# Building the edge counts of a graph kernel: batches of six cut at run time, or a fixed number of chunks for each destination tile

## The chip, the cores and the metric

The kernel runs on one core of one Trainium2 chip. The metric is device time in microseconds (us) of that core from the first to the last instruction and what lies around them; three runs of the kernel before gave 725.31 us in the median (723.9 to 727.74). A core has a matrix engine (TensorE, in profiles PE for its matmuls and PEld for its weight loads), a vector engine (VectorE, DVE), a scalar engine (ScalarE, ACT), GpSimd (POOL) and a queue that issues DMAs (SP). Each runs its own instruction stream, and streams meet through semaphores.

## The reference

Inputs are node features x (3125 x 128), 100,000 edges (src, dst) sorted by dst, one of 9 types for each edge, and weights. Two graph layers follow one another, each with a residual and a layer norm:

```python
# layer 0: messages summed per destination, then a GRU cell
msg = h[src] @ W_msg.T + b_msg + edge_embed[edge_type]
messages = segment_sum(msg, dst, 3125)
x = layernorm(x + gru_cell(messages, x, W_ih, W_hh, b_ih, b_hh))
# layer 1: two SAGE layers with a mean over the neighbours
neigh = segment_sum(h[src], dst, n) / max(degree, 1)
h = relu(h @ w_self1 + neigh @ w_neigh1 + b1); ... second layer the same way
x = layernorm(x + result)
```

All sums over edges are linear, so the kernel first counts, for each destination and source, how many edges run between them (a 3125 x 3125 matrix of small numbers), and for each destination how many edges of each type it has. Each aggregation is then a dense matmul with that matrix. Destinations are drawn with a density that falls from the first node to the last; the host only reverses and reorders rows.

## The kernel before

Nodes are taken in reverse order, so that the thin end of the destinations comes first. The counting stage works through 50 destination tiles (`SUBS`): 48 of 64 destinations and two of 32 and 21. Edges lie in 782 columns of 128 (chunks); a chunk's 128 edges stand on the 128 partitions.

For a chunk two matrices are made and multiplied on TensorE. `D` (128 edges x 128) is a one-hot of the edge's row in the destination tile, where one bit of the source chooses between two halves of 64; it is a compare of `dst_key` with `row_key` (`dst_one_hots`, L701). `S` (128 edges x 169) has 160 columns for the source: 5 high parts times 32 low parts, with a weight that packs further bits of the source into the digits of a float, and behind them 9 columns for the type. The 32 low columns are a compare on VectorE (`low_one_hots`, L708, into a buffer `low`), the 5 high parts are made on GpSimd (`high_rows`, L517, into a ring `high` of four batches), their product on VectorE (`src_products`, L716) gives the 160 columns, and the type columns are an outer product of two small tables on GpSimd (`type_rows`, L525, into `S[..., SPAN:ROW]`). TensorE adds `D.T @ S` of all chunks of a tile up in one PSUM bank (`one_pass`, L1037).

Chunks come in 131 batches of six, counted through the whole edge list. A tile's first and last batch are read at run time: `sub_entry` loads a word of the table `entries`, which a chain of small VectorE operations (L648 to L656) makes out of the number of chunks that end above each tile's border. A batch in which one tile ends and the next begins is multiplied twice, the second time with the one-hots of the new tile in `D_again`. Each batch is worked in two halves of three chunks (`V`); there is one `S` and one `D` of six chunks, so VectorE may write a half when TensorE has read that half of the batch before (`halves_done`). VectorE, GpSimd and ScalarE run these batches in loops with registers, and addresses in `dst_key`, `low_key`, `high`, `low` and `typ_part` are worked out of the batch number at each turn. TensorE has `LEAST[s]` batches of each tile written out and the rest in a loop.

When a tile is counted, TensorE closes the bank with a matmul of zeros (L1056), ScalarE copies it out (`packed_out`, L1447, L1448), TensorE turns it (`turn_sub`, L1014, L1015; issued in the tile after the next, behind its first batch), ScalarE copies a pair of turned tiles (`packedT_in`, L1453), VectorE takes digits out of it by shift and mask (`take_digits`, four of L695 for a pair of tiles, at the start of every second tile), and ScalarE stores them as bf16 columns of `AT` (`store_digits`, L1478). `row_keys` (L506) on GpSimd makes the compare row of each tile.

Between the batches TensorE has pieces of other work: matmuls of x with finished columns of `AT` (`early_matmuls`, L996), as many for each tile as `EARLY_PLAN` says and cut into pieces by the tile's batches. VectorE splits x into bf16 parts at the second and third tile (`x_rest` L767, `x_low` L773). Behind the last tile come the GRU, the SAGE layers and the last norm; they need the whole matrix.

If the counted edges don't add up to 100,000, a flag sends all engines into a general path that works edge by edge.

Of the kernel before, what the change touches and what calls it, by code (L numbers as in the profile page):

```python
# [18 lines left out]

N, E, F, H2, NTYPE = 3125, 100000, 128, 256, 9  # L20
P = 128
# [4 lines left out]
CHUNKS = -(-E // P)  # L26
FULL = E // P
TAIL = E - FULL * P
U = 6
V = U // 2  # L30
# [6 lines left out]
LEAST_RUNS = ((0, 34, 1), (34, 42, 2), (42, 45, 3), (45, 46, 4), (46, 47, 5), (47, 48, 7), (48, 49, 5), (49, 50, 9))  # L37
LEAST = tuple(n for lo, hi, n in LEAST_RUNS for _ in range(lo, hi))
BATCHES = -(-CHUNKS // U)
assert BATCHES < 1 << 10 and sum(LEAST) < BATCHES and len(LEAST) == SUBS  # L40
DIVIDE = -(-(1 << 16) // U)
assert all(n * DIVIDE >> 16 == n // U for n in range(CHUNKS + U)) and (CHUNKS + U) * DIVIDE < 1 << 24
CP = CHUNKS + 3 * U
assert (BATCHES + 2) * U <= CP
# [3 lines left out]
ROW = WIDE + -WIDE % 4  # L48
# [22 lines left out]
LAST_DIGITS = 5  # L71
assert 1 < LAST_DIGITS <= LEAST[SUBS - 1]
# [3 lines left out]
def graph_kernel(nc, x, xT, dst_c, dst_t, src_c, src_t, typ_c, typ_t, wmsgT, bmsg, embed, wihT, whhT,  # L76
# [33 lines left out]
    A_at, B_at, W_at = region(part_bytes), region(part_bytes), region((HIGHS + 3 + 4) * CP * 2)  # L110
# [3 lines left out]
    packedT = place(r, "packedT", [P, 2 * P], i32)  # L114
# [4 lines left out]
    high = place(r, "high", [P, HIGH_RING * U, HIGHS, 2], bf16)  # L119
    low_key = place(r, "low_key", [P, CP, 2], u16)  # L120
# [18 lines left out]
    typ_key, typ_four, typ_one = (place(r, n, [P, CP], u16) for n in ("typ_key", "typ_four", "typ_one"))  # L139
    thr = place(r, "thr", [SUBS, 1], fp32)  # L140
    tcol = place(r, "tcol", [SUBS, 1], fp32)
    at_i = place(r, "at_i", [1, SUBS + 1], i32)
    spans, plain, least, words, extra = (place(r, n, [1, SUBS], fp32) for n in ("spans", "plain", "least", "words", "extra"))
# [6 lines left out]
    typ_part = place(r, "typ_part", [P, 3 + 4, CP], bf16)  # L150
# [38 lines left out]
    entries = place(r, "entries", [1, SUBS], i32)  # L189
# [4 lines left out]
    low_of = place(r, "low_of", [P, LOW], u16)  # L194
# [28 lines left out]
    with ctx:  # L223
# [18 lines left out]
        def sub_entry(eng, s):  # L242

            entry = eng.value_load(entries[0:1, ds(s, 1)], min_val=0, max_val=(1 << 20) - 1)
            first = (entry & 1023).with_bounds(min_val=0, max_val=BATCHES)
            more = (entry >> 10).with_bounds(min_val=1, max_val=BATCHES)
            return first, more
# [8 lines left out]

        def first_chunk(b):
            return b * U if isinstance(b, int) else (b * U).with_bounds(min_val=0, max_val=CP - U)

        def high_slot(b, n=0):  # L260
            return ((b & (HIGH_RING - 1)) * U + n).with_bounds(min_val=0, max_val=(HIGH_RING - 1) * U + n)

        def low_slot(b, n=0):

            return (b & (RING - 1)) * U + n if isinstance(b, int) else ((b & (RING - 1)) * U + n).with_bounds(min_val=n, max_val=(RING - 1) * U + n)

        def halves_before(b, s, h):

            return 2 * b + 2 * s + (h - 1)
# [72 lines left out]
        def _(sp):  # L342
# [14 lines left out]
            sp.wait_ge(sem("edges_placed"), 1)  # L357
# [116 lines left out]
        def _(pool):  # L474
# [9 lines left out]
            g.iota(low_of[:, :], pattern=[[1, LOW]], base=KEY_EXP, channel_multiplier=0, allow_small_or_imprecise_dtypes=True)  # L484
            g.iota(thr[:, :], pattern=[[SUB, 1]], base=N - 1, channel_multiplier=-SUB, allow_small_or_imprecise_dtypes=True)
            for lo, hi, n in LEAST_RUNS:
                g.memset(least[:, lo:hi], n)
                g.iota(plain[:, lo:hi], pattern=[[n, hi - lo]], base=1024 * n + sum(LEAST[:lo]), channel_multiplier=0,
                       allow_small_or_imprecise_dtypes=True)
            g.memset(at_i[:, SUBS:SUBS + 1], BATCHES - 1)  # L490
# [14 lines left out]
            def row_keys(s, par, last=0):  # L505
                g.tensor_tensor(row_key[:, par, :].bitcast(i32), rows_of[:, last, :].bitcast(i32),  # L506
                                sub_off[:, ds(s, 1), :].rearrange("p a b -> p (a b)").bitcast(i32).to_broadcast([P, P // 2]), ALU.add).then_inc(sem("row_key_set"), 1)

            row_keys(0, 0)
            row_keys(1, 1)  # L510
            g.memset(xp[:, TILES - 1, :, :], 0.0).then_inc(sem("xp_zeroed"), 1)

            def high_rows(b):

                c0 = first_chunk(b)
                shape = [P, U, HIGHS, 2]
                g.tensor_tensor(high[:, ds(high_slot(b), U), :, :] if not isinstance(b, int) else high[:, b * U:b * U + U, :, :],  # L517
                                is_high[:, :, ds(c0, U)].rearrange("p a c -> p c a").unsqueeze(3).to_broadcast(shape),
                                src_w[:, ds(c0, U)].bitcast(bf16).unsqueeze(2).unsqueeze(3).to_broadcast(shape), ALU.mult).then_inc(sem("high_set"), 1)

            def type_rows(b, h):

                shape, rows = [P, V, 3, 4], slice(h * V, h * V + V)
                of = typ_part[:, :, ds(first_chunk(b) + h * V, V)].rearrange("p k c -> p c k")
                g.tensor_tensor(S[:, rows, SPAN:ROW].rearrange("p c (k l) -> p c k l", k=3), of[:, :, 0:3].unsqueeze(3).to_broadcast(shape),  # L525
                                of[:, :, 3:7].unsqueeze(2).to_broadcast(shape), ALU.mult).then_inc(sem("types_placed"), 1)

            pool.wait_ge(sem("keys_set"), 1)
            high_rows(0)
            type_rows(0, 0)  # L530
            type_rows(0, 1)
            high_rows(1)
# [4 lines left out]
            pool.wait_ge(sem("high_set"), 2)  # L537
            pool.wait_ge(sem("types_placed"), 2)
# [8 lines left out]
            def sub_rows(s, next_par, next_last=0):  # L547

                first, more = sub_entry(pool, s)
                if next_par is not None:  # L550
                    pool.wait_ge(sem("D_set"), first * 2)
                    row_keys(s + 1, next_par, next_last)
                with pool.Fori(1, more + 1) as i:
                    b = first + i
                    for h in range(2):
                        pool.wait_ge(sem("halves_done"), halves_before(b, s, h))
                        type_rows(b, h)
                    high_rows(b + 1)
                return first + more

            sub_rows(0, None)
            with pool.Fori(0, (MAIN_SUBS - 2) // 2) as u:
                sub_rows(2 * u + 1, 0)
                sub_rows(2 * u + 2, 1)
            sub_rows(MAIN_SUBS - 1, 0, 1)
            sub_rows(MAIN_SUBS, 1, 1)
            final = sub_rows(MAIN_SUBS + 1, None)
            pool.wait_ge(sem("high_set"), final + 2)
            settle(pool, "edges_placed")
# [62 lines left out]
        def _(dve):  # L632
# [15 lines left out]
            then(v.tensor_scalar(at_i[:, 0:SUBS], PS[0:1, 6, 0:SUBS], float(CHUNKS - 1), float(DIVIDE), ALU.min, ALU.mult))  # L648
            then(v.tensor_scalar(at_i[:, 0:SUBS], at_i[:, 0:SUBS], 16, None, ALU.logical_shift_right))
            then(v.tensor_tensor(spans[:, 0:SUBS], at_i[:, 1:SUBS + 1], at_i[:, 0:SUBS], ALU.subtract))  # L650
            v.tensor_tensor(extra[:, 0:SUBS], spans[:, 0:SUBS], least[:, 0:SUBS], ALU.subtract)
            then(v.scalar_tensor_tensor(out=words[:, 0:SUBS], in0=spans[:, 0:SUBS], scalar=1024.0, in1=at_i[:, 0:SUBS], op0=ALU.mult, op1=ALU.add))
            then(v.tensor_reduce(narrow[:, 0:1], extra[:, 0:SUBS], AX.X, ALU.min))
            v.tensor_tensor(extra[:, 0:SUBS], words[:, 0:SUBS], plain[:, 0:SUBS], ALU.subtract)
            then(v.tensor_scalar(narrow[:, 1:2], narrow[:, 0:1], 0.0, None, ALU.is_ge))
            v.scalar_tensor_tensor(out=entries[:, 0:SUBS], in0=extra[:, 0:SUBS], scalar=narrow[:, 1:2], in1=plain[:, 0:SUBS], op0=ALU.mult, op1=ALU.add).then_inc(sem("entries_set"), 1)  # L656
# [78 lines left out]
            def sub_edges(s, entry, between=lambda: None):  # L735
# [7 lines left out]
                if s == 0:  # L743
# [4 lines left out]
                    for h in range(2):  # L748
                        src_products(0, h)
# [968 lines left out]
```

## Time and profile before

| what | value |
|---|---|
| median of three runs | 725.31 us |
| profiled execution, its time | 726.23 us |
| its span (first to last instruction) | 724.5 us |
| mean granted TensorE clock | 0.95 |
| PE, busy in the span | 581.9 us (80%) |
| DVE | 398.0 us (55%) |
| POOL | 212.3 us (29%) |
| ACT | 199.1 us (27%) |
| counting stage, first to last pass on TensorE | 18.5 to 369.8 us |

The 40 slices of the page read as follows: each digit is the busy share of one slice of 18.1 us in tenths, so the first twenty belong to the counting stage.

```profile
PE   0377867667677677777788988989999999999995
DVE  6877787776777777888751357651010101244334
POOL 4844444444454454554520012230111012000000
```

### The profile page before, as it was taken

The numbers are of one execution on the slowest core, as the hardware profiler recorded it, in microseconds if no ns is written. First come the engines' busy times: TensorE is split into PE (matmuls) and PEld (weight loads), VectorE is DVE, ScalarE is ACT, GpSimd is POOL, SyncE is SP. The second block draws the span as 40 slices with busy tenths as digits, with TensorE's granted clock in tenths as the row PEclk, the third lists the DMA queues.
The fourth block names the chain that finished last, engine by engine and source line by source line (L and its number), as shares of the span: only waits on it lengthen the run. The fifth ranks groups of instructions, "written<-read, shape, count | busy, mean of one in ns | idle before, by whom it ended". The sixth has DMA issues, their size and how long they took to land.

```text
span 724.5 us, 15473 instructions
## 1 busy us (share of the span) xinstructions
PE 581.9 (80%) x3246; PEld 314.3 (43%) x3284; DVE 398.0 (55%) x1141; ACT 199.1 (27%) x414; POOL 212.3 (29%) x520
## 2 busy tenths in 40 slices
PE   0377867667677677777788988989999999999995
PEld 0244434334333334333443443534555547566662
DVE  6877787776777777888751357651010101244334
ACT  3255554443333222101211245631121112000000
POOL 4844444444454454554520012230111012000000
PEclk9999999998999998997998999999999999999998
DMA  5000000000000000000002012010111012212200
GB/s 168 1 1 1 0 1 1 1 0 1 1 1 0 1 1 0 1 1 1 2 5 82 14 30 59 17 46 16 45 45 44 0 44 61 63 49 68 59 18 16
DMA packets 29479, 17.53 MB, mean 24 GB/s; under 512 B 1846, under 2 KB 28228, under 8 KB 29430
## 3 DMA queue, kind: packets, MB, share of 16 engines
q1 hardware_dynamic: 29430, 16.90, 8.0%
q8 instruction: 28, 0.46, 0.3%
q14 instruction: 21, 0.17, 0.1%
HBM read 10.45 MB, written 6.44 MB: 23 GB/s over the span
## 4 chain that ended last, share of the span: by engine, by line
PE 50%; DVE 18%; issue 15%; DVEq 13%; ACT 2%; POOL 0%; DMA 0%; SPq 0%; POOLq 0%; ACTq 0%
PE PS L1416 11%; PE PS L1143 9%; PE PS L996 6%; DVEq L716 5%; PE PS L1037 5%; DVE S L716 4%; PE PS L1327 3%; DVE D L701 3%; DVEq L701 2%; DVEq L708 2%; DVE low L708 2%; PE PS L1380 2%; PE PS L1204 2%; DVEq L759 2%; DVE digits L695 1%
## 5 line engine op out<-in xcount | busy, mean ns | idle before, releaser
L1037 PE MATMUL PS<-S,D 128*128 128x169 bf16 x780 | 114.2, 263 | 98.6 <-DVE S L716 88.1
L525 POOL TENSOR_TENSOR S<-typ_part 128x36 bf16 (+1 forms) x262 | 94.0, 365 | 138.4 <-PE PS L1037 136.2
L1037 PEld LDWEIGHTS PS<-S,D 128*128 128x128 bf16 x780 | 56.9, 105 | 178.0 <-DVE S L716 174.7
L701 DVE TENSOR_TENSOR D<-row_key,dst_key 128x384 bf16<-128x384 bf16 x260 | 103.2, 397 | 44.2 <-PE PS L1037 37.2
L716 DVE TENSOR_TENSOR S<-high,low 128x480 bf16 (+1 forms) x262 | 109.8, 419 | 24.7 <-issue 23.9
L996 PE MATMUL PS<-AT,xp 128*128 128x512 bf16 x352 | 115.4, 425 | 1.7 <-issue 0.7
L1416 PE MATMUL PS<-xp,AT 128*128 128x384 bf16 (+1 forms) x525 | 85.6, 326 | 0.0
L1478 ACT ACTIVATE AT<-digits 128x3072 uint8 (+2 forms) x25 | 67.8, 2713 | 21.6 <-DVE digits L695 21.6
L1143 PE MATMUL PS<-AT,x1p 128*128 (+2 forms) x367 | 67.8, 341 | 1.6 <-DVE slot L919 1.2
L1416 PEld LDWEIGHTS PS<-xp,AT 128*128 (+2 forms) x525 | 51.5, 98 | 33.9 <-issue 0.3
L517 POOL TENSOR_TENSOR high<-is_high,src_w (+1 forms) x132 | 54.2, 410 | 10.5 <-DVE typ_part L674 9.2
L1447 ACT ACTIVATE packed<-PS 128x160 f32<-128x160 f32 x48 | 14.4, 300 | 146.0 <-PE PS L1056 146.0
L1037 PE MATMUL PS<-S,D_again 128*128 128x169 bf16 x300 | 41.8, 294 | 14.3 <-DVE S L716 12.6
L1143 PEld LDWEIGHTS PS<-AT,x1p 128*128 128x128 bf16 x375 | 31.7, 98 | 36.0 <-issue 2.0
L1037 PEld LDWEIGHTS PS<-S,D_again 128*128 128x128 bf16 x300 | 32.1, 121 | 28.7 <-DVE D_again L701 12.8
L996 PEld LDWEIGHTS PS<-AT,xp 128*128 128x128 bf16 x375 | 34.7, 106 | 13.3 <-issue 4.9
L951 DVE TENSOR_REDUCE slot<-PS 128x512 f32<-128x1536 f32 (+1 forms) x7 | 11.1, 1585 | 53.4 <-PE PS L1416 46.0
L604 POOL TENSOR_TENSOR slot<-slot,xp 128x512 f32<-128x512 f32 (+1 forms) x7 | 7.3, 1050 | 112.5 <-ACT xp L1559 112.5
L506 POOL TENSOR_TENSOR row_key<-rows_of,sub_off 128x64 int32<-128x64 int32 x50 | 26.6, 532 | 39.4 <-DVE D L701 25.9
L604 POOL TENSOR_TENSOR slot<-slot,x1p 128x512 f32<-128x512 f32 (+1 forms) x7 | 9.1, 1301 | 96.6 <-ACT x1p L1559 96.6
L708 DVE TENSOR_TENSOR low<-low_of,low_key 128x192 bf16 (+1 forms) x132 | 36.8, 279 | 0.6 <-issue 0.3
L1551 ACT ACTIVATE sd<-meanvar,eps 128x4 f32<-128x4 f32 (+2 forms) x14 | 4.2, 297 | 99.7 <-DVE meanvar L886 99.6
(188 smaller groups left out, 675.2 us busy)
## 6 DMA issues: line engine op xcount, KB each, us to landing
slot<-x_rows SPq DMA_DIRECT2D x12, 256.0 KB, 2.9
xstage<-x SPq DMA_DIRECT2D x6, 256.0 KB, 5.4
x_rows<-slot SPq DMA_DIRECT2D x6, 256.0 KB, 2.2
y_rows<-slot SPq DMA_DIRECT2D x6, 256.0 KB, 2.2
res_rows<-slot SPq DMA_DIRECT2D x6, 256.0 KB, 2.2
slot<-res_rows SPq DMA_DIRECT2D x6, 256.0 KB, 2.8
out_rows<-slot SPq DMA_DIRECT2D x6, 256.0 KB, 2.2
slot<-xT SPq DMA_DIRECT2D x3, 256.0 KB, 2.7
```

What stands on the lines that cost most here:

```text
L506: g.tensor_tensor(row_key[:, par, :].bitcast(i32), rows_of[:, last, :].bitcast(i32), sub_off[:, ds(s, 1), :].rearrange("p a b -> p (a b)") ...
L517: g.tensor_tensor(high[:, ds(high_slot(b), U), :, :] if not isinstance(b, int) else high[:, b * U:b * U + U, :, :], is_high[:, :, ds(c0, U ...
L525: g.tensor_tensor(S[:, rows, SPAN:ROW].rearrange("p c (k l) -> p c k l", k=3), of[:, :, 0:3].unsqueeze(3).to_broadcast(shape), of[:, :, 3: ...
L701: v.tensor_tensor(ring.rearrange("p u (a b) -> p u a b", b=2), row_key[:, par, :].bitcast(bf16).rearrange("p (a b) -> p a b", b=2).unsquee ...
L708: v.tensor_tensor(low[:, ds(low_slot(b), U), :].rearrange("p u (a b) -> p u a b", b=2), low_of[:, :].bitcast(bf16).rearrange("p (a b) -> p ...
L716: v.tensor_tensor(S[:, rows, 0:SPAN].rearrange("p u (g a b) -> p u g a b", g=HIGHS, b=2), factors.unsqueeze(3).to_broadcast(shape), low[:, ...
L996: ins = mm(PS[:, EARLY_BANKS[q], :], xp[:, j, s, :], AT[:, j, q * 512:q * 512 + 512], start=(j == 0 and s == 0), stop=(j == TILES - 1 and ...
L1037: ins = mm(PS[:, count_bank(s), 0:WIDE], ring[:, u, :], S[:, u, 0:WIDE], start=opens and u == 0, stop=False)
L1143: ins = mm(PS[:, 0, 0:w], parts[:, j, s, :], AT[:, j, ds(q * 512, w)], start=(j == 0 and s == 0), stop=(j == TILES - 1 and s == PARTS - 1))
L1327: ins = mm(PS[0:rows, bank, at:at + 2 * F], hid[a][:, n * P:n * P + rows], w2[:, a, :, :].rearrange("k w m -> k (w m)"), start=(a == 0), s ...
L1416: ins = mm(PS[0:rows, 4 * par + n, 0:PARTS * F], AT[:, j, ds(q * 512 + n * P, rows)], xp[:, j, :, :].rearrange("p s f -> p (s f)"), start= ...
L1478: a.activation(to, of, ACT.Copy, accum_out=count[:, ds(u, 1), 0:1].rearrange("p a b -> p (a b)")).then_inc(sem("digits_stored"), 1)
```

## The change

The number of chunks of a destination tile is no longer read from the data. `WINDOWS` holds for each tile a fixed number of chunks, worked out of the density of the destinations with a margin of 3.5 standard deviations (10 for the first tile, 68 for the last, 912 in all); only where the window starts is read at run time (`starts`, one clamp of the counted table). A window is cut into pieces of five to eight chunks (`PIECES`; 137 batches in all, two for each of the first 33 tiles, nine for the last). Every batch of every tile is written out in the code of each engine, `S` and `D` have two whole slots of eight chunks each, chosen when the code is written, and a batch belongs to one tile, so `D_again` is gone. Only the chunk number in `dst_key`, `one_key`, `is_high` and `src_w` is still a register.

The type columns and the 32 low columns are made by one compare (`one_hots`) straight into `S`, which now has 160 + 16 + 32 columns in a chunk's row; the matmul still reads the first 169. `type_rows` and the buffer `low` go, `src_products` reads its low factor out of `S` itself. The matmul of zeros goes, the last matmul of a tile closes the bank. GpSimd may be four batches ahead of VectorE's products.

```diff
-U = 6
-V = U // 2
+U = 8
...
+COUNTS = tuple(-(-n // U) for n in WINDOWS)
+PIECES = tuple(tuple(WINDOWS[s] * i // COUNTS[s] for i in range(COUNTS[s] + 1)) for s in range(SUBS))
+FIRST = tuple(sum(COUNTS[:s]) for s in range(SUBS + 1))
...
+TYPES = 16
+ONE_HOTS = TYPES + LOW
+ROW = SPAN + ONE_HOTS
...
-    S = place(r, "S", [P, U, ROW], bf16)
-    D = place(r, "D", [P, U, P], bf16)
-    D_again = place(r, "D_again", [P, U, P], bf16)
-    low = place(r, "low", [P, RING * U, LOW], bf16)
+    S = place(r, "S", [P, RING, U, ROW], bf16)
+    D = place(r, "D", [P, RING, U, P], bf16)
...
+        def first_chunk(eng, s):
+
+            return eng.value_load(starts[0:1, s:s + 1], min_val=0, max_val=CP - LARGEST) if s else 0
...
+            pool.wait_ge(sem("keys_set"), 1)
+            for s in range(SUBS):
+                if s == 1:
+                    pool.wait_ge(sem("starts_set"), 1)
+                c = first_chunk(pool, s)
+                for i in range(COUNTS[s]):
+                    k = FIRST[s] + i
+                    if k >= HIGH_RING:
+                        pool.wait_ge(sem("S_set"), k - HIGH_RING + 1)
+                    done = k - HIGH_RING + 1
+                    if done in FIRST[1:SUBS - 1]:
+                        row_keys(FIRST.index(done) + 1)
+                    at, m = chunks(s, i)
+                    high_rows(k, c + at, m)
...
-            v.tensor_scalar(low_key[:, :, :], src_4[:, :].unsqueeze(2).to_broadcast(twice), LOW - 1, KEY_EXP, ALU.bitwise_and, ALU.bitwise_or)
+            v.tensor_scalar(one_key[:, :, 1:3, :], src_4[:, :].unsqueeze(2).unsqueeze(3).to_broadcast([P, CP, 2, 2]), LOW - 1, KEY_EXP, ALU.bitwise_and, ALU.bitwise_or)
...
-            for n in range(3):
-                v.tensor_scalar(typ_part[:, n, :], typ_four[:, :], 4.0 * n, None, ALU.is_equal)
-            for n in range(4):
-                ins = v.tensor_scalar(typ_part[:, 3 + n, :], typ_one[:, :], float(n), None, ALU.is_equal)
-            ins.then_inc(sem("keys_set"), 1)
+            v.tensor_scalar(one_key[:, :, 0, :], typ_key[:, :].unsqueeze(2).to_broadcast(twice), KEY_EXP, None, ALU.bitwise_or).then_inc(sem("keys_set"), 1)
...
+            def one_hots(k, c, m):
+
+                shape = [P, m, 3, TYPES // 2, 2]
+                v.tensor_tensor(S[:, k % RING, 0:m, SPAN:ROW].rearrange("p u (k a b) -> p u k a b", k=3, b=2),
+                                one_of[:, :].bitcast(bf16).rearrange("p (k a b) -> p k a b", k=3, b=2).unsqueeze(1).to_broadcast(shape),
+                                one_key[:, ds(c, m), :, :].bitcast(bf16).unsqueeze(3).to_broadcast(shape), ALU.is_equal).then_inc(sem("one_hots_set"), 1)
...
+            def one_batch(s, i, c):
+
+                k = FIRST[s] + i
+                at, m = chunks(s, i)
+                if k >= RING:
+                    dve.wait_ge(sem("passes_done"), k - RING + 1)
+                one_hots(k, c + at, m)
+                if i == 0:
+                    dve.wait_ge(sem("row_key_set"), s + 1)
+                dst_one_hots(k, c + at, m, s % 2)
+                dve.wait_ge(sem("one_hots_set"), k + 1)
+                dve.wait_ge(sem("high_set"), k + 1)
+                src_products(k, m)
...
+                for i in range(COUNTS[s]):
+                    k = FIRST[s] + i
+                    pe.wait_ge(sem("S_set"), k + 1)
+                    m = chunks(s, i)[1]
+                    for u in range(m):
+                        ins = mm(PS[:, count_bank(s), 0:WIDE], D[:, k % RING, u, :], S[:, k % RING, u, 0:WIDE],
+                                 start=i == 0 and u == 0, stop=i == COUNTS[s] - 1 and u == m - 1)
+                    ins.then_inc(sem("passes_done"), 1)
+                    if i == 0 and s >= 2:
+                        turn_sub(s - 2)
...
+                    early_piece(s, i, COUNTS[s])
```

## Rows read from the trace of the kernel before

**Rows 1.** Stretches (set-up, counting, rest): busy PE, PEld, DVE, ACT, POOL; clock; DMA.
```profile
0.00:18.50 18.50, 0.32 (x2) 0.11 (x3) 12.04 (x36) 7.00 (x10) 8.48 (x51) 1.00 0.55 164
18.50:369.80 351.30, 249.04 (x1565) 136.53 (x1589) 276.00 (x813) 118.72 (x274) 170.96 (x441) 0.92 0.00 1
369.80:724.50 354.70, 332.58 (x1680) 177.63 (x1693) 109.99 (x293) 73.35 (x130) 32.91 (x29) 0.98 0.14 40
```

**Rows 2.** Waits, 18 to 370 us: who waited for whom, us, times, longest.
```profile
PE PS L1037 <- DVE S L716: 100.7, 183, 12.6
DVE D L701 <- PE PS L1037: 37.2, 43, 2.1
DVE S L716 <- issue: 23.9, 119, 0.6
```

**Rows 3.** Groups by line: count, busy us, mean ns, idle before and its releaser.
```profile
L1037 PE MATMUL PS<-S,D 128*128 128x169 bf16 x780 | 114.2, 263 | 98.6 <-DVE S L716 88.1 <-POOL S L525 7.2
L716 DVE TENSOR_TENSOR S<-high,low 128x480 bf16 (+1 forms) x262 | 109.8, 419 | 24.7 <-issue 23.9
L701 DVE TENSOR_TENSOR D<-row_key,dst_key 128x384 bf16<-128x384 bf16 x260 | 103.2, 397 | 44.2 <-PE PS L1037 37.2 <-issue 0.9
...
L517 POOL TENSOR_TENSOR high<-is_high,src_w (+1 forms) x132 | 54.2, 410 | 10.5 <-DVE typ_part L674 9.2
...
L1037 PE MATMUL PS<-S,D_again 128*128 128x169 bf16 x300 | 41.8, 294 | 14.3 <-DVE S L716 12.6 <-DVE D_again L701 1.7
L708 DVE TENSOR_TENSOR low<-low_of,low_key 128x192 bf16 (+1 forms) x132 | 36.8, 279 | 0.6 <-issue 0.3
...
L701 DVE TENSOR_TENSOR D_again<-row_key,dst_key 128x768 bf16<-128x768 bf16 x50 | 28.1, 561 | 2.2 <-issue 1.5 <-DVE dst_key L681 0.2
...
L695 DVE TENSOR_SCALAR digits<-packedT 128x256 int32<-128x256 int32 x98 | 22.1, 288 | 10.0 <-ACT packedT L1453 6.0 <-issue 3.9
...
L1014 PE MATMUL PS<-ident,packed 128*128 128x128 f32 x50 | 16.5, 330 | 0.2 <-issue 0.2
...
L1453 ACT ACTIVATE packedT<-PS 128x256 int32<-128x256 f32 x25 | 9.6, 383 | 46.6 <-PE PS L1015 46.6
...
L674 DVE TENSOR_SCALAR typ_part<-typ_one 128x800 bf16<-128x800 uint16 x4 | 1.2, 360 | 0.0
```

**Rows 4.** Timeline 27.1 to 28.0 us: start, duration, instruction; VectorE without a gap.
```profile
27.15 0.34 DVE L701 TENSOR_TENSOR D<-row_key,dst_key 128x384 bf16<-128x384 bf16 x1
...
27.42 0.24 DVE L708 TENSOR_TENSOR low<-low_of,low_key 128x192 bf16 x1
27.59 0.39 DVE L716 TENSOR_TENSOR S<-high,low 128x480 bf16 x1
27.74 6.29 POOL L506 TENSOR_TENSOR row_key<-rows_of,sub_off 128x64 int32<-128x64 int32 x1 [1.25 <-DVE D L701]
27.91 0.54 DVE L701 TENSOR_TENSOR D_again<-row_key,dst_key 128x768 bf16<-128x768 bf16 x1
```

**Rows 5.** Timeline 50.7 to 52.6 us: VectorE and GpSimd at work together.
```profile
50.79 0.70 POOL L525 TENSOR_TENSOR S<-typ_part 128x36 bf16 x2 [0.79 <-PE PS L1037]
...
50.84 0.44 DVE L701 TENSOR_TENSOR D<-row_key,dst_key 128x384 bf16<-128x384 bf16 x1
...
51.29 0.46 DVE L716 TENSOR_TENSOR S<-high,low 128x480 bf16 x1
51.52 0.38 POOL L517 TENSOR_TENSOR high<-is_high,src_w  x1
51.68 0.44 DVE L701 TENSOR_TENSOR D<-row_key,dst_key 128x384 bf16<-128x384 bf16 x1
...
52.04 0.25 DVE L708 TENSOR_TENSOR low<-low_of,low_key 128x192 bf16 x1
```

**Rows 6.** Timeline at 41 us and at 104 us: six passes of TensorE in a row.
```profile
40.95 1.01 PE L1037 MATMUL PS<-S,D_again 128*128 128x169 bf16 x6
...
103.97 0.61 PE L1037 MATMUL PS<-S,D_again 128*128 128x169 bf16 x6
```

More of the change, by code:

```diff
@@ L18 @@
 from contextlib import ExitStack
+from math import sqrt
 N, E, F, H2, NTYPE = 3125, 100000, 128, 256, 9
@@ L36, with window @@
 UNITS = SUBS // 2
[L37 to L44, printed above, removed]
+SPREAD = 3.5
+def window(lo, hi):
+    edges = E * (sqrt((N - lo) / N) - sqrt((N - hi) / N))
+    return min(CHUNKS, -(-int(edges + SPREAD * sqrt(edges) + P - 1) // P))
+STARTS = tuple(SUB * s if s < MAIN_SUBS else MAIN_ROWS + SUB_LAST * (s - MAIN_SUBS) for s in range(SUBS)) + (N,)
+WINDOWS = tuple(window(STARTS[s], STARTS[s + 1]) for s in range(SUBS))
+LARGEST = max(WINDOWS)
+COUNTS = tuple(-(-n // U) for n in WINDOWS)
+PIECES = tuple(tuple(WINDOWS[s] * i // COUNTS[s] for i in range(COUNTS[s] + 1)) for s in range(SUBS))
+FIRST = tuple(sum(COUNTS[:s]) for s in range(SUBS + 1))
+BATCHES = FIRST[SUBS]
+CP = CHUNKS
+assert LARGEST <= CP and min(COUNTS) >= 2 and max(b - a for p in PIECES for a, b in zip(p, p[1:])) <= U
 LOW, HIGHS = 32, 5
@@ L149, in graph_kernel @@
     is_high = place(r, "is_high", [P, HIGHS, CP], bf16)
-    typ_part = place(r, "typ_part", [P, 3 + 4, CP], bf16)
+    one_key = place(r, "one_key", [P, CP, 3, 2], u16)
+    packedT = place(r, "packedT", [P, 2 * P], i32)
     assert W_at + 8 * 2048 <= r[0] <= top[0]
@@ L188, in graph_kernel @@
     r = [Z_at]
-    entries = place(r, "entries", [1, SUBS], i32)
+    starts = place(r, "starts", [1, SUBS], i32)
     rows_of = place(r, "rows_of", [P, 2, P], u16)
@@ L193, in graph_kernel @@
     packed = place(r, "packed", [P, 2, SPAN], fp32)
-    low_of = place(r, "low_of", [P, LOW], u16)
+    one_of = place(r, "one_of", [P, ONE_HOTS], u16)
     unscale = place(r, "unscale", [P, 1], fp32)
@@ L240, in graph_kernel, with chunks @@
                    (gate_b[:, :], bgate), (b1_s[:, :], b1), (b2_b[:, :], b2.partition_broadcast(P))]
[L242 to L247, printed above, removed]
+        def first_chunk(eng, s):
+            return eng.value_load(starts[0:1, s:s + 1], min_val=0, max_val=CP - LARGEST) if s else 0
+        def chunks(s, i):
+            return PIECES[s][i], PIECES[s][i + 1] - PIECES[s][i]
         def settle(eng, name):
@@ L513, in high_rows @@
[L513 to L532, printed above, removed]
+            def row_keys(s):
+                last = 1 if s >= MAIN_SUBS else 0
+                g.tensor_tensor(row_key[:, s % 2, :].bitcast(i32), rows_of[:, last, :].bitcast(i32),
+                                sub_off[:, s:s + 1, :].rearrange("p a b -> p (a b)").bitcast(i32).to_broadcast([P, P // 2]), ALU.add).then_inc(sem("row_key_set"), 1)
+            def high_rows(k, c, m):
+                shape = [P, m, HIGHS, 2]
+                g.tensor_tensor(high[:, k % HIGH_RING, 0:m, :, :],
+                                is_high[:, :, ds(c, m)].rearrange("p a c -> p c a").unsqueeze(3).to_broadcast(shape),
+                                src_w[:, ds(c, m)].bitcast(bf16).unsqueeze(2).unsqueeze(3).to_broadcast(shape), ALU.mult).then_inc(sem("high_set"), 1)
@@ L545, in _ @@
             ins.then_inc(sem("fold_set"), 1)
[L547 to L569, printed above, removed]
+            pool.wait_ge(sem("keys_set"), 1)
[12 more added lines that the diff above has]
+                    high_rows(k, c + at, m)
+            assert FIRST[SUBS - 2] <= BATCHES - HIGH_RING
             general = is_general_after_flag(pool)
@@ L647, in _ @@
             dve.wait_ge(sem("table_rows"), 1)
[L648 to L656, printed above, removed]
+            v.tensor_scalar(starts[:, :], PS[0:1, 6, 0:SUBS], float(CP - LARGEST), None, ALU.min).then_inc(sem("starts_set"), 1)
             dve.wait_ge(sem("src_turned"), 1)
@@ L792, in between @@
                     take_digits(UNITS - 2)
-            entry = sub_entry(dve, 0)
+            dve.wait_ge(sem("starts_set"), 1)
+            following = 0
             for s in range(SUBS):
-                entry = sub_edges(s, entry, lambda: between(s))
+                c = following
+                if s == MAIN_SUBS:
+                    dve.wait_ge(sem("S_set"), FIRST[s])
+                    last_keys()
+                if s < SUBS - 1:
+                    between(s)
+                for i in range(COUNTS[s]):
+                    if s == SUBS - 1 and i == COUNTS[s] // 2:
+                        between(s)
+                    one_batch(s, i, c)
+                    if i == 0 and s + 1 < SUBS:
+                        following = first_chunk(dve, s + 1)
             def sum_out(q):
@@ L1018, in count_bank, with count_sub @@
                 return (s + 1) % 2
[L1020 to L1022 removed]
+            def count_sub(s):
                 if s >= 2:
                     pe.wait_ge(sem("packed_out"), s - 1)
[L1026 to L1050 removed]
+                for i in range(COUNTS[s]):
+                    k = FIRST[s] + i
[7 more added lines that the diff above has]
+                        turn_sub(s - 2)
                     if s == SUBS - 1 and i == 2:
@@ L1053, in count_sub @@
                         fold_types(0)
-                with pe.Fori(LEAST[s], more + 1) as i:
-                    one_pass(first + i, D)
-                mm(PS[:, count_bank(s), 0:1], zero[:, :], zero[:, 0:1], start=False, stop=True).then_inc(sem("subs_summed"), 1)
-                early_piece(s, pieces - 1, pieces)
-                return following
+                    early_piece(s, i, COUNTS[s])
             def fold_types(last):
@@ L1509, in _ @@
             act.wait_ge(sem("x_split"), NC + 1)
-            with act.Fori(1, UNITS - 1) as u:
+            for u in range(1, UNITS - 1):
                 unit_steps(u)
```

141 lines of the change are left out of this document (21 added, 120 removed).

## The prediction

> **What bounds the kernel now.** I read the page's slices first, then busy time by stretch, waits, groups by line, and the timeline of a few microseconds. The slices show two halves: up to about 370 us PE and DVE are both busy six to eight tenths, behind that PE is nearly full. The stretches give the border: counting takes 351.3 us, and what follows takes 354.7 us, in which PE is busy for 332.6 [rows 1]. The second part is not touched by the diff, so all that can be won lies in the first.
>
> In the counting stage no engine is full: DVE is occupied for 276.0 of 351.3 us, PE for 249.0 [rows 1]. The waits show that the two hand work to and fro: PE waited 100.7 us for the products in S, and DVE 37.2 us for PE to release a half of D, and 23.9 us for its own sequencer ahead of S ("issue") [rows 2]. PE's idle time ahead of the passes names S as well [rows 3]. DVE is what PE waits for, and DVE itself is idle for 351.3 - 276.0 = 75.3 us. The chain of the stage therefore runs over DVE: its work, its contention with POOL, and its idle time. These three are priced below.
>
> **Price of DVE work.** The time that an operation holds DVE is the distance to the next start where nothing stands between. D of 384 elements is followed after 27.42 - 27.15 = 0.27 us, low of 192 after 27.59 - 27.42 = 0.17, S of 480 after 27.91 - 27.59 = 0.32 [rows 4]. The first two give 0.10 us for 192 elements, 0.52 ns an element, and a fixed 0.07 us; S follows the line (0.07 + 0.25 = 0.32). By it the edge work before was 260 x 0.27 + 50 x 0.47 + 262 x 0.32 + 132 x 0.17 = 200 us [rows 3].
>
> After: one chunk needs 48 elements of types and low parts, 128 of D and 160 of S, 336 in all. 912 chunks x 336 x 0.52 ns = 159 us, and 137 batches x 3 instructions x 0.07 = 29 us: 188 us. So the work itself falls by only 12 us: the 1080 passes of before [rows 3] become 912, and the six small instructions of a batch become three larger ones, but the type columns move from POOL to DVE. The compare into S with a row of 208 columns is not in the trace; its bounds are the line above and half that rate for its 48 elements (+23 us); I take the line, since L708 has the same form.
>
> **Contention with POOL.** With POOL operations beside them, three DVE distances at 51 us are 0.45, 0.39 and 0.36 us [rows 5] where 0.27, 0.32 and 0.27 are free [rows 4]: 0.34 us for three POOL operations, 0.11 each. Before, POOL issued 441 operations in the stage [rows 1], about 48 us. This closes the account: 200 + 48 leaves 28 us of the 276 for other DVE work, and the digits alone are 96 x 0.22 = 21 us [rows 3]. I carry 30 us for digits, the splitting of x and the last tile's keys, all unchanged. After, POOL has 137 high rows (up to 80 elements instead of 60) and 50 row keys: 187 x 0.11 = 21 us, with 0.07 to 0.15 each as bounds (13 to 28).
>
> The Trainium skill (SBUF — State Buffer, "Who interferes with whom") says that a DVE instruction with two SBUF inputs contends with a GpSimd instruction that reads SBUF, and that whoever comes second is fully blocked for the whole instruction. The rows agree that they slow each other, but 0.11 us is less than the 0.27 to 0.38 of a POOL operation. By that rule 187 operations of about 0.3 us would cost 56 us instead of 21, and the time would be about 661 us (an estimate from that page).
>
> **Idle time of DVE.** The 37.2 us for PE goes: with two slots of whole batches DVE needs the pass before last. A batch holds DVE for 1.37 us on average (188 / 137). PE keeps up: its 249.0 us of the stage [rows 1] lose 168 passes of about 0.1 us [rows 6] and 50 matmuls of zeros, some 22 us, which leaves 227 against DVE's 188 + 30 + 21 = 239, and part of the 227 was at the slower of two paces (below). The 23.9 us of issue goes: slots are constants, and one register sum each is left for D and for the new compare, hidden under 1.37 us of work. What is late next is the digit chain. Of the first 33 tiles each has two batches, and digits at the start of an even tile need the turn of the tile three back, which PE issues behind the first batch of the tile just ahead. Passes (0.6, at the slow pace 1.0 [rows 6]), two transposes of 0.33 and the copy of 0.38 [rows 3] come to 1.6 to 2.0 us, and each hand-over between engines adds to it, against one DVE batch of 1.3. I take 0.6 us at 15 pairs, 9 us, with 0 and 1.2 us each as bounds. Tiles with three batches and more have slack. The wait ahead of the last keys, the first batch (no high row is ready) and the types folded in the last tile, behind which two slots of S stand waiting: 5 us, bounds 2 to 10. Sum of idle time: 14 us instead of 75.
>
> **Set-up and end.** The first compare of before stands 1.3 us ahead of the stretch, at 17.2 us. Seven type compares of 0.36 us go [rows 3]; two key tables of twice and four times the elements come. Net 1 us earlier, bounds 2.5 earlier and 1 later. The chain that made the table falls from nine small operations to one, but the next operation waits for the sources, so I cost it at nothing. The memsets that POOL loses lie ahead of a DMA's landing, also nothing. The last batch has eight passes in one piece, +0.2 us. SP loses one wait behind the stage that was met earlier anyway: nothing.
>
> **The sum.** DVE 188 + 30 + 21 + 14 = 253 us from 16.2, 269.2, and 0.8 us for the last pass: the stage ends at 270 instead of 369.8. That is 100 us less than the profiled execution's 726.23 (span 724.5 and 1.7 around it; 0.9 above the median): **626 us**. Bounds of the terms alone: 626 - 8 - 9 - 3 - 1.5 = 604, and 626 + 7 + 9 + 5 + 2 + 23 = 672.
>
> **Rivals.** *GpSimd starves (18%).* A row key that takes 0.3 us alone took 6.29 us while DVE ran without a gap [rows 4]. The new DVE stream is denser than the old one, and each product waits for a high row. Then POOL comes in only when its lead of four batches is used up and DVE stands still; its work is no longer beside DVE: 137 x 0.33 + 50 x 0.28 = 59 us instead of 21, of which the digit waits cover 9. Time 655 us. Against it: at 51 us POOL came in between DVE operations that also followed closely [rows 5].
>
> *TensorE becomes the bound (8%).* In the first tiles six passes take 1.01 us, later 0.61 [rows 6]; should PE stay at the slow pace through the stage, its 249 us [rows 1], less 168 passes and the zeros (about 22), would grow by up to a half, to about 330 us: 726 - 370 + 17 + 330 = 703 us. [...]
>
> *The hand-over decides, and it gets slower (5%).* Same place as the first, the wait for the high row ahead of each S, but with no lead left at all: every batch pays DVE to POOL, the operation, and back. A hand-over from DVE to POOL took 0.25 us (D of 27.15 ended at 27.49, the key began at 27.74 [rows 4]), an operation 0.41 [rows 3]: 0.25 + 0.41 + 0.25 and a third of a row key, 1.0 us a batch, 137 us. With 21 already in the sum that is +116, 742 us. It turns slower than before from 0.88 us a batch on. Against it: the ring lets POOL run four batches ahead, so a hand-over is paid for several rows at once.
>
> *The windows miss an edge (0%).* Then the general path would run, edge by edge. I laid the destinations of this seed against the windows: each of the 50 tiles has all its edges inside, with one or two chunks to spare in most.
>
> **How the numbers follow.** The forecast has 67%, the rivals 18, 8 and 5, and 2% is left for a gain that something unseen eats up whole. The range is that of the forecast's own terms, 604 to 672; starvation (655) lies in it, so it holds some 8 in 10. Half a per cent (3.6 us) is what a measurement of this kernel can tell from no change. Faster: 67 + 18 + 8 = 93%; slower 5%; the same 2%.
>
> **What would show it.** Right: D, S and the new compare at 0.52 ns an element, DVE idle in the stage below 20 us, the stage's end near 270 us, the part behind it at 355 us as before. The digit chain shows as a wait of the digits for the copy out of PSUM, at even tiles up to the 32nd. Wrong: S waiting for the high row in most batches (starvation), or DVE's new compare waiting for passes of PE (TensorE), or gaps without a releaser on DVE, which would mean that the written-out streams issue slower than I think.

## The result and the profile after

Four runs of the changed kernel took 613.49 us in the median (610.29 to 620.05), four of the kernel before beside them 726.52 us (723.9 to 730.37): a ratio of 0.8426, 95% interval 0.8346 to 0.8505. Runs over 1.5% above the fastest of their kernel (here the one of 620.05 us) are left out of the ratios. Forecast were 626 us and 604 to 672. The profiled execution took 610.29 us, its span is 608.4 us.

Busy tenths in 40 slices of 15.2 us, from the page of the kernel after: VectorE is at eight or nine tenths from the second to the 17th slice, where it stood at six to eight before.

```profile
PE   0377778777878887989978999999999999999994
...
DVE  5998999999999999922356762101000011333445
...
POOL 5643564444474564100011322011001030000000
```

The same three stretches as in [rows 1] (set-up, counting, rest), with the borders of this kernel: busy time of PE, PEld, DVE, ACT and POOL with instructions, then the granted clock and the DMA share.

```profile
0.00:15.00 15.00, 0.32 (x2) 0.11 (x2) 8.50 (x15) 6.70 (x10) 8.86 (x33) 1.00 0.70 202
15.00:257.40 242.40, 185.65 (x1368) 111.96 (x1369) 235.87 (x524) 117.04 (x275) 119.42 (x185) 0.99 0.00 1
257.40:608.40 351.00, 330.02 (x1698) 176.35 (x1695) 109.95 (x293) 73.38 (x130) 32.93 (x29) 0.99 0.14 40
```

Counting fell from 351.3 to 242.4 us, and VectorE's idle time in it from 75.3 to 242.40 - 235.87 = 6.5 us. The waits of that stretch (who waited for whom, us in total, times, longest), against [rows 2]:

```profile
POOL high L501 <- DVE S L666: 88.1, 73, 3.8
...
PE PS L962 <- DVE S L666: 64.6, 74, 11.3
...
DVE digits L646 <- ACT packedT L1363: 3.0, 7, 0.7
...
DVE S L652 <- PE PS L962: 1.8, 3, 0.8
DVE S L666 <- POOL high L501: 0.6, 2, 0.3
...
DVE D L659 <- issue: 0.2, 1, 0.2
```

VectorE hardly waits any more (the last four rows are 5.6 us together; before, 37.2 for PE and 23.9 of issue), and PE and POOL wait for VectorE: the stage has one bound engine instead of two that take turns. The groups of the page that answer to [rows 3] (busy us, mean ns, idle ahead):

```profile
L962 PE MATMUL PS<-S,D 128*128 128x169 bf16 x912 | 100.3, 255 | 66.6 <-DVE S L666 64.6
...
L501 POOL TENSOR_TENSOR high<-is_high,src_w 128x60 bf16 (+4 forms) x137 | 100.8, 739 | 93.5 <-DVE S L666 88.1
L666 DVE TENSOR_TENSOR S<-high,S 128x960 bf16<-128x960 bf16 (+3 forms) x137 | 104.8, 765 | 0.6 <-POOL high L501 0.6
...
L659 DVE TENSOR_TENSOR D<-row_key,dst_key 128x768 bf16<-128x768 bf16 (+3 forms) x137 | 83.4, 609 | 0.2 <-issue 0.2
...
L652 DVE TENSOR_TENSOR S<-one_of,one_key 128x288 bf16<-128x288 bf16 (+3 forms) x137 | 43.8, 319 | 1.9 <-PE PS L962 1.8
```

And from the timeline of the kernel after (start, duration, instruction): one batch without a gap, which answers to [rows 4], a GpSimd operation that was shut out, and the last passes of the stage.

```profile
21.48 0.27 DVE L652 TENSOR_TENSOR S<-one_of,one_key 128x240 bf16<-128x240 bf16 x1
21.68 0.47 DVE L659 TENSOR_TENSOR D<-row_key,dst_key 128x640 bf16<-128x640 bf16 x1
22.08 0.56 DVE L666 TENSOR_TENSOR S<-high,S 128x800 bf16<-128x800 bf16 x1
22.57 0.28 DVE L652 TENSOR_TENSOR S<-one_of,one_key 128x240 bf16<-128x240 bf16 x1
...
83.01 4.08 POOL L501 TENSOR_TENSOR high<-is_high,src_w 128x60 bf16 x1 [1.80 <-DVE S L666]
...
86.93 1.22 DVE L646 TENSOR_SCALAR digits<-packedT 128x256 int32<-128x256 int32 x4
87.06 0.34 POOL L495 TENSOR_TENSOR row_key<-rows_of,sub_off 128x64 int32<-128x64 int32 x1
...
256.64 0.76 PE L962 MATMUL PS<-S,D 128*128 128x169 bf16 x8 [0.20 <-DVE S L666]
```

The distances between the first four starts are 0.20, 0.40 and 0.49 us for 240, 640 and 800 elements: 0.07 us and 0.52 ns an element give 0.19, 0.40 and 0.49. The high row at 83 us held POOL for 4.08 us and ended when VectorE turned to the digits. The last passes end at 257.4 us (before, 369.8).

### The profile page after: what moved, and what is told of

Its sections match the earlier page's. It is cut to its first block, busy times and chain, and to the rows that moved or that the text cites. A ratio compares the mean times of both kernels' runs of the same rounds, so it can differ in the third digit from the quotient of the medians.

```text
span 608.4 us, 9797 instructions
## 1 busy us (share of the span) xinstructions
PE 516.0 (85%) x3066; PEld 288.4 (47%) x3066; DVE 354.3 (58%) x832; ACT 197.1 (32%) x414; POOL 161.2 (26%) x246
## 4 chain that ended last, share of the span: by engine, by line
PE 50%; DVE 27%; issue 12%; POOL 4%; DVEq 3%; ACT 3%; POOLq 0%; DMA 0%; SPq 0%; ACTq 0%
PE PS L1326 13%; PE PS L1053 11%; DVE D L659 7%; DVE S L666 5%; DVE S L652 4%; PE PS L1237 4%; DVE digits L646 3%; POOL high L501 3%; PE PS L1290 2%; PE PS L1114 2%; PE PS L962 2%; PE PS L1151 2%; PE PS L929 2%; PE PS L1225 2%; PE PS L1226 1%
## 5 line engine op out<-in xcount | busy, mean ns | idle before, releaser
L962 PE MATMUL PS<-S,D 128*128 128x169 bf16 x912 | 100.3, 255 | 66.6 <-DVE S L666 64.6
L962 PEld LDWEIGHTS PS<-S,D 128*128 128x128 bf16 x912 | 71.1, 104 | 125.3 <-DVE S L666 60.6
L501 POOL TENSOR_TENSOR high<-is_high,src_w 128x60 bf16 (+4 forms) x137 | 100.8, 739 | 93.5 <-DVE S L666 88.1
L666 DVE TENSOR_TENSOR S<-high,S 128x960 bf16<-128x960 bf16 (+3 forms) x137 | 104.8, 765 | 0.6 <-POOL high L501 0.6
L929 PE MATMUL PS<-AT,xp 128*128 128x512 bf16 x375 | 100.7, 383 | 0.0
L659 DVE TENSOR_TENSOR D<-row_key,dst_key 128x768 bf16<-128x768 bf16 (+3 forms) x137 | 83.4, 609 | 0.2 <-issue 0.2
L1388 ACT ACTIVATE AT<-digits 128x3072 bf16<-128x3072 uint8 (+1 forms) x25 | 67.8, 2713 | 2.5 <-DVE digits L646 1.9
L652 DVE TENSOR_TENSOR S<-one_of,one_key 128x288 bf16<-128x288 bf16 (+3 forms) x137 | 43.8, 319 | 1.9 <-PE PS L962 1.8
L1357 ACT ACTIVATE packed<-PS 128x160 f32<-128x160 f32 x48 | 14.6, 305 | 72.5 <-PE PS L962 71.9
L646 DVE TENSOR_SCALAR digits<-packedT 128x256 int32<-128x256 int32 x98 | 26.2, 327 | 8.6 <-ACT packedT L1363 8.5
L849 DVE COPY slot<-PS 128x512 f32<-128x512 f32 (+1 forms) x7 | 4.4, 625 | 45.0 <-PE PS L1218 45.0
```

What stands on the lines that cost most here:

```text
L501: g.tensor_tensor(high[:, k % HIGH_RING, 0:m, :, :], is_high[:, :, ds(c, m)].rearrange("p a c -> p c a").unsqueeze(3).to_broadcast(shape), ...
L646: v.tensor_scalar(digits[:, word, :], packedT[:, :], bits * word, mask, ALU.logical_shift_right, ALU.bitwise_and).then_inc(sem("digits_tak ...
L652: v.tensor_tensor(S[:, k % RING, 0:m, SPAN:ROW].rearrange("p u (k a b) -> p u k a b", k=3, b=2), one_of[:, :].bitcast(bf16).rearrange("p ( ...
L659: v.tensor_tensor(D[:, k % RING, 0:m, :].rearrange("p u (a b) -> p u a b", b=2), row_key[:, par, :].bitcast(bf16).rearrange("p (a b) -> p ...
L666: v.tensor_tensor(S[:, k % RING, 0:m, 0:SPAN].rearrange("p u (g a b) -> p u g a b", g=HIGHS, b=2), high[:, k % HIGH_RING, 0:m, :, :].unsqu ...
L929: ins = mm(PS[:, EARLY_BANKS[q], :], xp[:, j, s, :], AT[:, j, q * 512:q * 512 + 512], start=(j == 0 and s == 0), stop=(j == TILES - 1 and ...
```

## Experiments

The theory: VectorE's stream sets the stage; the second slot took its waits away, and what is left is its work, the contention with GpSimd and a few hand-overs. The rivals: GpSimd starves, or the gain comes from the smaller work and the written-out code. The part behind the stage is the same code in all kernels here, yet takes 349.9 to 357.4 us in their profiles, the shortest at a granted clock of 0.99 (as a share of the upper of its two levels, 2.4 GHz), the longest at 0.97. Effects of a few us are therefore read from the end of the stage (257.4 us after) as well as from the time.

**One batch of lead for VectorE (e1_one_ahead).**

```diff
-                if k >= RING:
-                    dve.wait_ge(sem("passes_done"), k - RING + 1)
+                if k >= 1:
+                    dve.wait_ge(sem("passes_done"), k)
```

> The changed kernel, but VectorE may begin a batch only when TensorE has finished the batch just before it, not the one before that. Theory (the second slot of S and D took away most of VectorE's idle time): each of 137 batches now waits for a whole pass, 0.6 to 0.75 us plus two hand-overs of 0.1, so 0.9 us a batch, +120 us, about 735 us, and VectorE's idle time in the counting stage grows from 6 to about 125 us. Rival (the idle time of before was the sequencer's register work, and the slots matter little): under +30 us, below 645 us.

723.34 us (719.23 to 727.23), ratio to before 0.997 (0.9931 to 1.0009); the stage ends at 365.8 us. Its stage and its waits:

```profile
15.00:366.40 351.40, 206.01 (x1371) 119.54 (x1372) 233.56 (x524) 117.72 (x278) 61.65 (x184) 0.94 0.00 1
```

```profile
PE PS L962 <- DVE S L666: 155.1, 132, 10.8
...
DVE S L652 <- PE PS L962: 116.5, 118, 1.6
...
DVE D L659 <- issue: 0.3, 2, 0.2
```

VectorE is busy for about as long (233.56 us against 235.87), and the 116.5 us of its waits for PE, where the expectation had 120, are as large as the whole gain. Fewer passes, larger instructions, the joint compare and the written-out code don't make the stage shorter by themselves. The parts don't add up, though: this kernel hands over whole batches of five to eight, the kernel before halves of three. Nor is all idle time of before the missing slot's: of its issue gaps (23.9 us ahead of S) 0.3 us is left here without the second slot, so these went with the written-out code or the larger instructions. What the second slot alone would do to the kernel before, no run shows.

**Lead of GpSimd (e2_lead_one, e10_lead_two).** `HIGH_RING = 1`, then `HIGH_RING = 2`, instead of 4.

> The changed kernel with a ring of one batch of high rows instead of four: GpSimd may make a batch's high rows only when VectorE's product of the batch before is done. Theory (GpSimd does get shut out while VectorE runs without a gap, and only its lead of four batches keeps that off the path): GpSimd comes in only when the compares of the batch are through, so each product waits about 0.35 us for the operation and 0.25 for the hand-over, 137 x 0.6 = +80 us, about 690 us, with idle time of VectorE ahead of S released by the high rows. Rival (GpSimd slips in between two VectorE operations): the high rows are made beside the compares, at most +20 us, below 635 us.

> The kernel after with two places for high rows instead of four. With one place the stage ended 24 us later and VectorE waited 23 us for GpSimd. If single operations of GpSimd are shut out for several microseconds (4 to 6 us were seen, which is two to four batches) and this takes the lead away, two places still cost a good part, 8 to 15 us (621 to 628 us). If the 23 us were the plain hand-over paid in every batch (84 waits of 0.3 us), a second place hides it, and the time is that of after within 0.5%, the wait for GpSimd below 4 us.

One place: 634.54 us (634.02 to 639.82), ratio 0.8764 (0.8698 to 0.8831), stage end 281.4, later by 24.0. Two places: 612.81 us (610.6 to 616.18), ratio 0.8454 (0.8398 to 0.851), stage end 257.6. VectorE's wait for the high row, first with one place, then with two:

```profile
DVE S L666 <- POOL high L501: 23.0, 84, 0.6
```

```profile
DVE S L666 <- POOL high L501: 0.5, 2, 0.3
```

So starvation isn't the rule, and the expectation of +80 us for one place fell: even without lead the price is 84 waits of 0.27 us, a plain hand-over, and a second place hides it. GpSimd was held up for over 4 us in four places of the stage with a lead of four, once with two and once with one: single events, which cost VectorE under 1 us in all once there is a lead.

**Contention, doubled and removed (e3_high_twice, e4_no_high).** The first issues each high row twice, the first time into a buffer that nobody reads; the second makes high rows for the first four batches alone and holds the flag of the edge count at 'all counted'.

```diff
# e3_high_twice
+    again = place(r, "again", [P, U, HIGHS, 2], bf16)
...
-                g.tensor_tensor(high[:, k % HIGH_RING, 0:m, :, :],
+                if k:
+                    pool.wait_ge(sem("high_again"), k)
+                for to, name in ((again[:, 0:m, :, :], "high_again"), (high[:, k % HIGH_RING, 0:m, :, :], "high_set")):
+                    g.tensor_tensor(to,
...
# e4_no_high
+                if k >= HIGH_RING:
+                    g.memset(high[:, k % HIGH_RING, 0, 0, 0:1], 1.0).then_inc(sem("high_set"), 1)
+                    return
...
```

> The changed kernel, each high-row operation of GpSimd issued twice, the first time into a scratch tile. Theory (a GpSimd operation costs VectorE about 0.1 us beside it): 137 x 0.08 to 0.11 = +11 to +15 us, about 625 us. Rival 1 (the loser is blocked for the whole instruction): 137 x 0.3 to 0.4 = +41 to +55 us. Rival 2 (GpSimd has no slack, its lead runs out): VectorE idle ahead of S released by the high rows, +40 us or more.

> The changed kernel without the high rows behind the fourth batch: GpSimd writes one element there instead and signals, so the source columns of S are not the reference's, and the check of the edge count is held at 'all counted'. Theory (0.1 us a GpSimd operation): 137 x 0.09 to 0.11 = 12 to 15 us less, about 598 us, and the stage's VectorE time is its work of 188 and 30 us plus what 50 row keys cost. Rival (blocked for the whole instruction): 40 us or more less. Second rival (VectorE doesn't lose to GpSimd at all, the new stream shuts it out): no difference.

Twice: 623.33 us (622.23 to 632.48), ratio 0.8577 (0.8509 to 0.8645), stage end 269.4, +12.0. None: 604.47 us (603.19 to 605.68), ratio 0.8331 (0.8278 to 0.8384), stage end 246.5, -10.9. The stretches of the two stages:

```profile
15.00:269.40 254.40, 187.03 (x1368) 111.12 (x1369) 249.30 (x523) 117.72 (x276) 177.06 (x321) 1.00 0.01 1
```

```profile
15.00:246.50 231.50, 182.84 (x1368) 112.18 (x1369) 222.57 (x523) 117.21 (x276) 90.61 (x184) 0.96 0.00 1
```

VectorE's busy time goes from 235.87 to 249.30 and to 222.57 us with the same instructions: a high row costs the stage 12.0 / 137 = 0.09 us one way and 10.9 / 133 = 0.08 the other, and VectorE's busy time 0.10 both ways. It is contention, not waiting.

**Two compares instead of one (e5_two_compares).** Types and low parts in an instruction each.

```diff
-                                one_of[:, :]... one_key[:, ds(c, m), :, :]..., ALU.is_equal).then_inc(sem("one_hots_set"), 1)
+                for n, lo, hi in ((0, 0, TYPES), (1, TYPES, ONE_HOTS)):
+                    ins = v.tensor_tensor(S[:, k % RING, 0:m, SPAN + lo:SPAN + hi]..., one_of[:, lo:hi]..., one_key[:, ds(c, m), n, :]..., ALU.is_equal)
+                ins.then_inc(sem("one_hots_set"), 1)
```

> The changed kernel with the one compare for types and low parts taken apart into two, of 16 and of 32 columns, into the same places. Theory (an instruction has a fixed price of 0.07 us and 0.52 ns an element): +137 x 0.07 = +10 us, about 622 us. Rival (the compare over both is dearer than the line says because of its access pattern): no difference or a gain.

625.27 us (621.35 to 627.55), ratio 0.8569 (0.8522 to 0.8615), stage end 267.2, +9.8: 137 fixed costs of 0.07 us are 9.6. The compares of this kernel in its stage:

```profile
L653 DVE TENSOR_TENSOR S<-one_of,one_key 128x96 bf16<-128x96 bf16 (+7 forms) x274 | 55.0, 239 | 1.9 <-PE PS L964 1.5
```

**Width of the windows (e6_wide_windows, e7_narrow_windows).** `SPREAD = 8.0` (991 chunks, 143 batches) and `SPREAD = 1.5` (879 and 134; all edges of these inputs still lie inside) instead of 3.5 (912 and 137).

> The changed kernel with a margin of 8 standard deviations instead of 3.5: 991 chunks in 143 batches instead of 912 in 137. Theory (VectorE bounds the stage, all else is hidden): 79 x 336 x 0.52 ns = 13.8 us, 6 batches x 3 x 0.07 = 1.3 and 6 x 0.1 for GpSimd, +16 us, about 628 us. Rival (something else bounds the stage, the digit chain or ScalarE): under +6 us.

> The changed kernel with a margin of 1.5 standard deviations: 879 chunks in 134 batches, which still hold all edges of these inputs. Theory (VectorE bounds): 33 x 336 x 0.52 ns = 5.8 us, 3 x 0.2 = 0.6 and 0.3 for GpSimd, 6.7 us less, about 606 us. Rival (in the thin tiles the digit chain takes over, since most of the chunks saved lie there): 0 to 2 us less.

Wide: 624.56 us (623.67 to 626.87), ratio 0.857 (0.8527 to 0.8612), stage end 272.0, +14.6. Narrow: 603.22 us (600.74 to 604.52), ratio 0.8269 (0.8235 to 0.8303), stage end 250.6, -6.8. With 0.175 us a chunk and 0.21 a batch, 79 chunks and 6 batches more are 15.1 us, 33 and 3 less are 6.4. The narrow one beats both kernels, by a smaller margin for other data: an edge outside its window sends everything into the general path.

**Issue (e8_reload).** The first chunk of a tile is loaded from its table again after each batch, on VectorE's sequencer.

```diff
-                    if i == 0 and s + 1 < SUBS:
+                    if s + 1 < SUBS:
```

> The changed kernel, where VectorE's sequencer loads the next tile's start from the table after each batch instead of once a tile: 87 loads more of about 0.55 us each. Theory (the sequencer runs ahead of the engine and has about a microsecond of slack a batch): no difference within 0.5%. Rival (the sequencer is close to the bound, as in the kernel before, where gaps of issue stood ahead of S): up to 87 x 0.55 = +48 us.

615.1 us (610.59 to 619.33), ratio 0.8434 (0.8384 to 0.8484), stage end 257.3, unchanged. The trace has 79 loads more, not 87 (128 instead of 49, since the last tile loads none). The line gives the count, then the shortest, median and longest load in ns:

```profile
L249 DVEq TENSOR_LOAD <-starts x128: 298/305/550, 15.1 to 239.6; - x128
```

VectorE's sequencer has slack for them behind batches of 1.4 us.

**The account of before (e9_before_no_types).** The kernel before, with type rows for the first batch alone.

```diff
                 of = typ_part[:, :, ds(first_chunk(b) + h * V, V)].rearrange("p k c -> p c k")
+                if not isinstance(b, int):
+                    settle(pool, "types_placed")
+                    return
```

> The kernel before, in which GpSimd computes the type columns of the first batch alone and for every later half only signals; the type counts are not the reference's. This tests the term 'contention 48 us' of the account of before. My theory (each GpSimd operation costs the edge work of VectorE about 0.11 us, bounds 0.07 to 0.15): 258 operations less take 18 to 39 us, most likely 28, out of VectorE's busy time in the counting stage (276 us before), and the time falls by about as much, to 690 to 710 us. Rival: the stage of before is set by the hand-over between VectorE and TensorE, and what VectorE wins it waits longer: busy time falls, its idle time (75 us) grows by as much, and the time stays within 0.5% of before.

723.98 us (719.98 to 726.28) against 725.48, ratio 0.9957 (0.9921 to 0.9993). My theory fell: the time didn't go to 690 to 710 us. The rival has the time right, within 0.5%, but not the reason. In the profile the stage ends at 364.5 us, 5.3 earlier than before; the part behind it took 357.4 us instead of 354.7, and VectorE's idle time in the stage grew by only 2.2 us (346.00 - 268.45 = 77.55, against 75.30). The counting stretch that answers to [rows 1], up to this kernel's own stage end, VectorE's waits, and a piece of VectorE's timeline:

```profile
18.50:364.50 346.00, 248.90 (x1588) 134.68 (x1589) 268.45 (x813) 118.92 (x274) 81.64 (x181) 0.93 0.00 1
```

```profile
DVE D L704 <- PE PS L1040: 33.3, 40, 2.0
DVE S L719 <- issue: 24.9, 123, 0.6
...
DVE D L704 <- issue: 5.9, 33, 0.4
```

```profile
99.42 0.25 DVE L711 TENSOR_TENSOR low<-low_of,low_key 128x192 bf16 x1
99.59 0.40 DVE L719 TENSOR_TENSOR S<-high,low 128x480 bf16 x1
100.16 0.36 DVE L704 TENSOR_TENSOR D<-row_key,dst_key 128x384 bf16<-128x384 bf16 x1 [0.17 <-issue]
100.71 0.41 DVE L719 TENSOR_TENSOR S<-high,low 128x480 bf16 x1 [0.20 <-issue]
```

260 instructions of GpSimd are gone (441 to 181), and VectorE's busy time in the stage falls by 7.6 us (276.00 to 268.45) instead of 28. The timeline shows why. The D at 100.16 runs with no GpSimd operation beside it and still holds VectorE for its whole 0.36 us, because S behind it starts late (issue); the free distance in [rows 4], where the next instruction stands ready, is 0.27. A gap thus costs its idle time and 0.09 us of busy time ahead of it, the overlap that the next instruction would have had. I took the occupied time of every edge instruction (D, low parts and S) in the stage's timeline, less the free distance, and sorted it by whether a gap of over 0.03 us follows. Before: 24.0 us at 267 instructions ahead of a gap, 22.4 us at 432 without one. Here: 23.5 us at 272, and 16.1 at 427. After: 1.9 us at 17, and 12.1 at 394. GpSimd adds little to an instruction that a gap follows anyway: before, 48 of them with no GpSimd operation beside them stood 0.085 us over the free distance, 153 beside one that went on 0.083, and 66 in whose time one ended 0.109.

## Why the prediction was right, point by point

- **Work, 188 us: right.** The free distances of the kernel after lie on the line, the new compare too, and three experiments priced it by difference: chunks (e6, e7) and instructions (e5) within a microsecond of 0.52 ns and 0.07 us.
- **Contention, 48 us before: the step that failed.** "441 operations at 0.11" closed the account with a wrong cause. Some 22 us were contention, 24 us the overlap lost at gaps, which the removal of 260 GpSimd operations did not give back (e9: 23.5 us). That the total agreed is luck, since the prediction had no term for the overlap. The gain held all the same, because the change takes away the gaps themselves.
- **Contention, 21 us after: about right.** VectorE's stage of 256.6 - 15.0 = 241.6 us, less 188, 30 and 6.5, leaves 17; by the sorting above 12 of them stand at edge instructions without a gap and 2 at those with one, and the other VectorE work took 33.7 us instead of 30. 0.08 to 0.09 us an operation (e3, e4) stands in the bounds of 0.07 to 0.15. The Trainium skill (SBUF — State Buffer, "Who interferes with whom") calls the port pair that the two engines share an exclusive lock, and says of VectorE's 2-port modes that the loser is blocked for the whole instruction. An estimate by that rule is 0.3 us for each high row (316 ns in e1); on VectorE's side these runs show 0.08 to 0.09.
- **Idle time, 14 us: too large.** 6.5 us. The digit chain took 3.0 us in 7 waits, where I had 9 in 15: the chain ran in the cover of the batches more often than I gave it. The wait for the high row came to 0.6 us.
- **First compare, 16.2 us:** 15.0, inside its bounds.
- **Stage end, 270 us:** 257.4. Of the 12.6 us, 7.5 are idle time, 1.2 the set-up, about 4 contention.
- **Part behind, unchanged:** 351.0 against 354.7 us, at a clock of 0.99 against 0.98. It moves by as much between kernels that don't differ in it; whether the change has a share stays open. 257.4 + 351.0 + 1.9 is the time of 610.3.
- **Rivals.** Starvation: seen in single operations, of no account with a lead of two (e10). TensorE: no, it was busy for 185.65 of 242.4 us at a granted clock of 0.99, where the prediction had 227. It took off the passes that went and left the pace: 1080 passes took 156.0 us before, 0.144 each, and 912 took 100.3, 0.110 each. Early passes were slow in this kernel too (six took 1.03 us at 37 us and 0.60 at 66 us), though the granted clock reads 1.00 in both places; why, no run shows. Hand-over at every batch: no; without any lead it would have cost 24 us (e2), not 116. Windows: all edges lay inside.

What changed in the 109 us of the stage, by the account above: idle time -69, overlap lost at gaps -22, work -10 (the instructions inside the stage come to 198 us before, not 200), contention at edge instructions -10, other VectorE work +3, which is -108.

## What to carry to other kernels

Where two engines take turns, look for the slot that makes each wait for the other before counting instructions: here the whole 113 us were gone again without the second slot (e1). When busy time exceeds the free distances, ask first whether gaps follow the instructions, since here an engine with 267 gaps looked 24 us busier than its work; an account that closes doesn't prove the names of its terms. Once one engine was the bound without gaps, each of its instructions and elements counted in full, and could be priced to a microsecond (e5 to e7).

## What the runs showed of the hardware

- VectorE's edge instructions cost 0.09 us more when the next doesn't stand ready (D of 384 elements: 0.36 alone ahead of a gap, 0.27 followed).
- A GpSimd operation beside a VectorE stream without gaps is mostly slowed (high rows take 739 ns in the mean, 316 in e1, where VectorE stands still a third of the time) and now and then shut out for many VectorE instructions (4.08 us at 83 us). VectorE pays only where the operation ends: in the kernel after, of the edge instructions that no gap follows, 187 beside an operation that went on took their free distance (0.00 us over in the mean), as did 88 with none beside them, and 119 in whose time one ended took 0.10 us more. In e4 the row keys were shut out longer, as if they had taken the place of the high rows:

```profile
L495 POOL TENSOR_TENSOR row_key<-rows_of,sub_off 128x64 int32<-128x64 int32 x48 | 79.9, 1664 | 46.9 <-DVE S L670 46.9
```

Why one operation slips in and the next does not was not settled: their starts, relative to the VectorE instruction beside them, look alike.
